# Local attention: one unit for both heads in two PSUM banks, instead of one unit per head in one bank

**Trace summary.** The page is one execution under the profiler, slowest core; times in us unless marked ns, Lnnn a source line. Parts: engine busy times, 40 slices in busy tenths (PEclk is TensorE's granted clock), DMA queues, the critical chain, the costliest instruction groups (busy, mean ns, idle before and its releaser), DMA issues.

```text
span 2383.9 us, 32658 instructions; the slowest of 8 cores (2369.3 to 2383.9 us)
## 1 busy us (share of the span) xinstructions
PE 2139.0 (90%) x11008; PEld 861.9 (36%) x11008; DVE 970.0 (41%) x1550; ACT 912.0 (38%) x1301; POOL 666.6 (28%) x973
## 2 busy tenths in 40 slices
PE   3998899998997887899999998988888999999995
PEld 1432222322442332344444443433332444444442
DVE  1313433323874555422432211774565222534326
ACT  0135667778573434412121121754444211222200
POOL 1021111102353246422121101542545342224203
PEclk8998999999995788899999999985887999999998
DMA  9040010104303000177214421112000495039301
GB/s 200 19 71 1 1 36 1 36 1 75 103 18 54 1 1 1 19 116 116 40 27 77 74 36 36 36 18 36 1 1 1 80 169 96 16 48 164 80 9 71
DMA packets 65453, 118.58 MB, mean 50 GB/s; under 512 B 7420, under 2 KB 9596, under 8 KB 65296
## 3 DMA queue, kind: packets, MB, share of 16 engines
q0 software_dynamic: 46576, 82.85, 22.3%
q1 hardware_dynamic: 18720, 33.65, 4.6%
HBM read 173.79 MB, written 16.78 MB: 80 GB/s over the span
## 4 chain that ended last, share of the span: by engine, by line
PE 77%; DVE 7%; issue 6%; ACT 5%; POOL 3%; DMA 2%; SPq 1%; DVEq 0%; ACTq 0%; POOLq 0%
PE PS L1391 13%; PE PS L1335 13%; PE PS L1337 13%; PE PS L390 5%; PE PS L694 3%; PE PS L370 3%; PE PS L295 3%; PE PS L303 2%; PE PS L903 2%; PE PS L237 2%; PE PS L727 2%; PE PS L231 2%; PE PS L1164 2%; ACT AR L560 2%; PE PS L928 1%
## 5 line engine op out<-in xcount | busy, mean ns | idle before, releaser
L1335 PE MATMUL PS<-AR 128*128 128x512 bf16 (+1 forms) x1408 | 537.1, 381 | 5.3 <-DVE AR L1444 5.3
L1337 PE MATMUL PS<-AR 128*128 128x512 bf16 (+1 forms) x1408 | 536.7, 381 | 0.0
L1391 PE MATMUL PS<-AR 128*128 128x512 bf16 (+1 forms) x1408 | 318.8, 380 | 7.5 <-DVE AR L1444 7.5
L1444 DVE SCALAR_TENSOR_TENSOR AR<-PS,FBIA,AR 128x512 bf16<-128x512 f32 (+1 forms) x176 | 131.9, 750 | 472.6 <-ACT AR L1416 472.6
L560 ACT ACTIVATE AR<-PS 128x1024 bf16<-128x1024 f32 (+1 forms) x320 | 270.4, 902 | 126.1 <-PE PS L370 124.5
L1416 ACT ACTIVATE AR<-PS,FBIA 128x512 bf16<-128x512 f32 (+1 forms) x176 | 120.7, 687 | 485.2 <-PE PS L1337 485.1
L1237 ACT ACTIVATE AR<-PS 128x1024 bf16<-128x1024 f32 x144 | 143.8, 999 | 257.0 <-PE PS L1142 256.6
L1568 POOL DMA_DIRECT2D AR<-fw1p x176 | 94.7, 546 | 440.2 <-PE PS L1337 439.3
L1391 PEld LDWEIGHTS PS<-AR 128*128 128x128 bf16 (+1 forms) x1408 | 134.1, 98 | 193.8 <-issue 44.8
L1335 PEld LDWEIGHTS PS<-AR 128*128 128x128 bf16 (+1 forms) x1408 | 138.6, 98 | 176.7 <-issue 13.6
L1337 PEld LDWEIGHTS PS<-AR 128*128 128x128 bf16 (+1 forms) x1408 | 138.6, 98 | 166.7 <-issue 3.3
(11 more groups left out here) (140 smaller groups left out, 2841.5 us busy)
## 6 DMA issues: line engine op xcount, KB each, us to landing
AR<-fw1p POOLq DMA_DIRECT2D x176, 256.0 KB, 5.5
AR<-fw POOLq DMA_DIRECT2D x42, 256.0 KB, 7.1
XT<-xt SPq DMA_DIRECT2D x32, 256.0 KB, 19.2
xin_spill<-XT SPq DMA_DIRECT2D x32, 256.0 KB, 4.4
AR<-rot SPq DMA_DIRECT2D x32, 256.0 KB, 4.8
XT<-xin_spill POOLq DMA_DIRECT2D x32, 256.0 KB, 8.5
out_xt<-XT SPq DMA_DIRECT2D x32, 256.0 KB, 2.5
AR<-wkvT POOLq DMA_DIRECT2D x16, 256.0 KB, 25.0
```

The costliest lines, as they stand in the source:

```text
L1335: pe.matmul(out=bank(e, ch, 0, 512, 0, hcs), lhsT=e.w1(c, 0)[:, dc * 128:dc * 128 + hcs], rhs=e.h2n(ch, dc), start=(dc == 0), stop=(dc == ...
L1337: i = pe.matmul(out=bank(e, 2 + ch, 0, 512, 0, hcs), lhsT=e.w1(c, 1)[:, dc * 128:dc * 128 + hcs], rhs=e.h2n(ch, dc), start=(dc == 0), stop ...
L1391: i = pe.matmul(out=bank(e, 4 + j % 2), lhsT=e.w2(c)[0:HCS[c], j % 8 * 128:j % 8 * 128 + 128], rhs=e.u(c)[0:HCS[c], j // 8 * 512:j // 8 * ...
L1444: dve.scalar_tensor_tensor(out=e.u(c)[0:hcs, ch * 512:(ch + 1) * 512], in0=bank(e, ch, 0, 512, 0, hcs), scalar=e.B1A(l, c)[0:hcs, 0:1], in ...
```

**Timings so far.**

| quantity | value |
|---|---|
| median of the timed runs | 2386.95 us |
| profiled execution, its own time | 2385.82 us |
| span of its slowest core (8 cores: 2369.3 to 2383.9 us) | 2383.9 us |
| TensorE busy over the span | 2139.0 us, 90% |
| VectorE, ScalarE, GpSimd busy | 970.0, 912.0, 666.6 us |
| mean granted TensorE clock of that core | 0.922 of full speed |
| local attention, layer 0 | about 724 to 990 us of the span |
| local attention, layer 1 | about 1588 to 1857 us of the span |

**Computes.**

```python
bq = q.reshape(b, h, w, WINDOW, d) * QK_SCALE          # WINDOW = 512, d = 64
bk, bv = (look_around(bk), look_around(bv))            # the window before and the own one
sim = jnp.einsum('bhwid,bhwjd->bhwij', bq, bk)
mask = (i < j) | (i > j + WINDOW) | (j == -1)
sim = jnp.where(mask, -jnp.finfo(sim.dtype).max, sim)
attn = jax.nn.softmax(sim, axis=-1)                    # needs the maximum of each row
out = jnp.einsum('bhwij,bhwjd->bhwid', attn, bv)
x = x + o @ wo                                         # INNER = 512 to 1024
h = shift_token(x); mu, var = ...; h = (h - mu) / jnp.sqrt(var + 1e-05) * lg + lb
```

**Change tried.**

- The units of the maxima take both heads of the pair at once, one head in each of banks 6 and 7, and their matmuls alternate between the heads. VectorE reduces both banks in one instruction.
- For windows 1 to 3, four units `back` (the 512 keys before a query tile, their first 128 masked) and one unit `own` (four diagonal blocks for both heads) stand in place of four units `cut` and eight units `mid`. For window 0, four units `max` stand in place of eight.
- A unit `wo` makes two output tiles, one in each bank, and VectorE adds both to the residual in one instruction.
- All units use banks 6 and 7 together, so each waits for the reader of the unit just ahead (`unit_before`). The scores keep their two pairs of banks.
- Beside this, three buffers instead of two serve the first half of the layer norm's application, ScalarE's last operation of it comes one step later, and TensorE waits for the last two units ahead of the MLP instead of within it. The mask constants are rearranged to suit (not shown).

```diff
...
@@ -166,9 +166,9 @@
 
     e.lnw = lambda c, dc: (
         (ar[:, o_x + dc * 1024: o_x + dc * 1024 + 512], ar[:, o_x + dc * 1024 + 512: o_x + dc * 1024 + 1024]) if c == 0
-        else (e.h2n(1, dc), ar[:, o_z + 5120 + dc * 512: o_z + 5632 + dc * 512] if dc < 4 else e.oT(dc - 4)[:, 0:512])
+        else (e.h2n(1, dc), ar[:, o_z + 6144 + dc * 512: o_z + 6656 + dc * 512] if dc < 4 else e.oT(dc - 4)[:, 0:512])
         if c == 1 else e.lnx[dc % 2])
-    e.TR = lambda c, dc: (ar[:, o_z + 3072 + dc % 2 * 1024: o_z + 4096 + dc % 2 * 1024].bitcast(F32) if c < 2
+    e.TR = lambda c, dc: (ar[:, o_z + 3072 + dc % 3 * 1024: o_z + 4096 + dc % 3 * 1024].bitcast(F32) if c < 2
                           else (e.NUM, e.RDN)[dc % 2])
 
     e.zw = lambda c, dc: e.lnx[dc % 2] if c < 3 else (e.h2n(0, dc), e.h2n(1, dc))
@@ -181,8 +181,18 @@
     return e.xt[:, dc * T + c0: dc * T + c0 + n]
 
 
+def xs2(e, dc, c0, n=512):
+
+    return e.xt[:, dc * T:(dc + 2) * T].rearrange("p (d t) -> p d t", d=2)[:, :, c0:c0 + n]
+
+
 def bank(e, i, c0=0, c1=512, p0=0, p1=128):
     return e.ps[p0:p1, i * 512 + c0: i * 512 + c1]
+
+
+def bank2(e, i, c1=512):
+
+    return e.ps[:, i * 512:(i + 2) * 512].rearrange("p (b c) -> p b c", b=2)[:, :, 0:c1]
 
 
 
...
@@ -860,9 +871,8 @@
 
 
     if WP[n][0] == 0:
-        return [("max", n, side, r) for r in range(4) for side in range(2)] + [("row", n, 0, 0)]
-    return ([("cut", n, side, r) for r in (0, 2) for side in range(2)] +
-            [("mid", n, side, r) for r in range(4) for side in range(2)] + [("row", n, 0, 0)])
+        return [("max", n, 0, r) for r in range(4)] + [("row", n, 0, 0)]
+    return [("back", n, 0, r) for r in range(4)] + [("own", n, 0, 0), ("row", n, 0, 0)]
 
 
 def unit_table():
@@ -884,7 +894,7 @@
             at = slots if u in row else i * slots // len(units)
             table[s0 + at // 2][at % 2].append(u)
             number[u] = j
-            j += 2 if u[0] == "sums" else 1
+            j += 1
     return table, number
 
 
@@ -892,9 +902,22 @@
 UNIT_AT = {j: u for u, j in NUMBER.items()}
 
 
+def unit_bank(j):
+
+    return 6
+
+
+def unit_before(j):
+
+    return j - 1 if j > 0 else None
+
+
+def score_bank(s):
+    return 2 * (s % 2)
+
+
 def wait_unit(eng, e, l, j):
 
-    j = j if j in UNIT_AT else j - 1
     eng.wait_ge(*e.g.on("unit_row" if UNIT_AT[j][0] == "row" else "unit_out", l, j))
 
 
@@ -909,31 +932,40 @@
     g = e.g
     kind, a, b, r = u
     j = NUMBER[u]
-    bk = 6 + j % 2
-    if j > 1:
-        wait_unit(pe, e, l, j - 2)
+    bk = unit_bank(j)
+    if unit_before(j) is not None:
+        wait_unit(pe, e, l, unit_before(j))
+    elif j == 0:
+        pe.wait_ge(*g.on("fv_out", l, 15))
     else:
-        pe.wait_ge(*g.on("fv_out", l, 14 + j))
-    if kind in ("max", "mid", "cut"):
+        pe.wait_ge(*g.on("p_log", l, 31))
+    if kind in ("max", "back", "own"):
         w, hp = WP[a]
         ti = 4 * w + r
-        ks, qs = e.kTf(hp)[b * 64:b * 64 + 64, :], e.qT(hp)[b * 64:b * 64 + 64, :]
+        halves = [(bk + side, e.kTf(hp)[side * 64:side * 64 + 64, :], e.qT(hp)[side * 64:side * 64 + 64, :])
+                  for side in range(2)]
         if hp == 0 and u == max_units(a)[0]:
             pe.wait_ge(*g.on("p_fin", l, 8 * w + 7))
     if kind == "max":
-        pe.matmul(out=bank(e, bk, 0, r * 128 + 128), lhsT=qs[:, ti * 128:(ti + 1) * 128], rhs=ks[:, 0:r * 128 + 128],
-                  start=True, stop=False)
-        i = pe.matmul(out=bank(e, bk, r * 128, r * 128 + 128), lhsT=e.IDENT, rhs=e.MTF, start=False, stop=True)
-    elif kind == "mid":
-        i = pe.matmul(out=bank(e, bk, 0, 384), lhsT=qs[:, ti * 128:(ti + 1) * 128], rhs=ks[:, ti * 128 - 384:ti * 128],
-                      start=True, stop=True)
-    elif kind == "cut":
+        for at, ks, qs in halves:
+            pe.matmul(out=bank(e, at, 0, r * 128 + 128), lhsT=qs[:, ti * 128:(ti + 1) * 128],
+                      rhs=ks[:, 0:r * 128 + 128], start=True, stop=False)
+        for at, ks, qs in halves:
+            i = pe.matmul(out=bank(e, at, r * 128, r * 128 + 128), lhsT=e.IDENT, rhs=e.MTF, start=False, stop=True)
+    elif kind == "back":
+        for at, ks, qs in halves:
+            pe.matmul(out=bank(e, at), lhsT=qs[:, ti * 128:(ti + 1) * 128], rhs=ks[:, ti * 128 - 512:ti * 128],
+                      start=True, stop=False)
+        for at, ks, qs in halves:
+            i = pe.matmul(out=bank(e, at, 0, 128), lhsT=e.IDENT, rhs=e.MTB, start=False, stop=True)
+    elif kind == "own":
         for q in range(4):
-            tq = ti + q // 2
-            tk = tq - 4 if q % 2 == 0 else tq
-            pe.matmul(out=bank(e, bk, q * 128, q * 128 + 128), lhsT=qs[:, tq * 128:(tq + 1) * 128],
-                      rhs=ks[:, tk * 128:(tk + 1) * 128], start=(q == 0), stop=False)
-        i = pe.matmul(out=bank(e, bk), lhsT=e.IDENT, rhs=e.MCUT, start=False, stop=True)
+            t = slice((4 * w + q) * 128, (4 * w + q + 1) * 128)
+            for at, ks, qs in halves:
+                pe.matmul(out=bank(e, at, q * 128, q * 128 + 128), lhsT=qs[:, t], rhs=ks[:, t], start=(q == 0),
+                          stop=False)
+        for at, ks, qs in halves:
+            i = pe.matmul(out=bank(e, at), lhsT=e.IDENT, rhs=e.MOWN, start=False, stop=True)
     elif kind == "row":
         pe.wait_ge(*g.on("nm_in", l, a))
         for q in range(4):
@@ -943,13 +975,13 @@
             pe.wait_ge(*g.on("fo_out", l, 4 * a + 3))
             if a == 0:
                 pe.wait_ge(*g.on("fwo", l))
-        i = pe_fwo(pe, e, a, b, bk)
+        for d in range(2):
+            i = pe_fwo(pe, e, a, b + d, bk + d)
     else:
-        wait_unit(pe, e, l, j - 1)
         for s in range(2):
             for dc in range(DC):
                 pe.wait_ge(*g.on("fa_square" if s else "fa_cast", l, a, dc))
-                i = pe.matmul(out=bank(e, 13 - bk if s else bk), lhsT=e.OND, rhs=e.lnw(a, dc)[s], start=(dc == 0),
+                i = pe.matmul(out=bank(e, bk + s), lhsT=e.OND, rhs=e.lnw(a, dc)[s], start=(dc == 0),
                               stop=(dc == DC - 1))
     i.then_inc(*g.done("unit_mm", l, j))
 
...
@@ -1131,7 +1164,7 @@
         tj = 4 * w + tp
         for side in range(2):
             h = slice(side * 64, side * 64 + 64)
-            pe.matmul(out=bank(e, 2 * (s % 2) + side, c0, c0 + q1 - q0), lhsT=e.kTf(hp)[h, tj * 128:(tj + 1) * 128],
+            pe.matmul(out=bank(e, score_bank(s) + side, c0, c0 + q1 - q0), lhsT=e.kTf(hp)[h, tj * 128:(tj + 1) * 128],
                       rhs=e.qT(hp)[h, w * 512 + q0:w * 512 + q1], start=(tp, q0, q1, c0) == parts(n, k)[0], stop=False)
     if k == 0:
         pe.wait_ge(*g.on("unit_row", l, NUMBER[("row", n, 0, 0)]))
...
@@ -1175,7 +1208,7 @@
 
 def early_units(k):
 
-    return max_units(0)[2 * (k - 28):2 * (k - 27)] if k > 27 else []
+    return max_units(0)[k - 28:k - 27] if k > 27 else []
 
 
 def pe_attention(pe, e, l):
@@ -1235,7 +1268,7 @@
         if s == 2:
             act.wait_ge(*g.on("p_fin", l, 31))
         act.activation(out=e.ptF(s).rearrange("p (h c) -> p h c", h=2)[:, :, c0:512],
-                       in_=bank(e, 2 * (s % 2), 0, 1024).rearrange("p (h c) -> p h c", h=2)[:, :, c0:512],
+                       in_=bank(e, score_bank(s), 0, 1024).rearrange("p (h c) -> p h c", h=2)[:, :, c0:512],
                        func=AF.Exp).then_inc(*g.done("fp_exp", l, s))
         if s > 0:
             for u in UNITS[s - 1][0] + UNITS[s - 1][1]:
@@ -1247,9 +1280,10 @@
             act_f_rden(act, e, l, n - 1)
         if rows_at(n, k) is not None:
             act_fa_rstd(act, e, l, rows_at(n, k))
-        c, dcs = apply_at(*FSTEPS[s - 1]) if s > 0 else (0, ())
+        c, dcs = apply_at(*FSTEPS[s - 2]) if s > 1 else (0, ())
         for dc in dcs:
             act_fa_h2(act, e, l, c, dc)
+    act_fa_h2(act, e, l, 1, 6)
     act_fo_num(act, e, l, 15)
     act_f_den(act, e, l, 15)
     act_f_rden(act, e, l, 15)
...
```

The VectorE side, shortened; `bank2` (above) spans both banks:

```diff
-    bk = 6 + j % 2
+    bk = unit_bank(j)
...
+    mx = e.MX.rearrange("p (s r) -> p s r", s=2)
     if kind == "max":
...
+        dve.tensor_reduce(out=mx[:, :, r], in_=bank2(e, bk, r * 128 + 128), axis=AX.X, op=ALU.max).then_inc(
+            *g.done("unit_out", l, j))
+    elif kind == "back":
+        dve.tensor_reduce(out=mx[:, :, r], in_=bank2(e, bk), axis=AX.X, op=ALU.max).then_inc(*g.done("unit_out", l, j))
+    elif kind == "own":
+        dve.tensor_reduce(out=e.MXL, in_=bank(e, bk, 0, 1024).rearrange("p (t c) -> p t c", t=8), axis=AX.X,
                           op=ALU.max).then_inc(*g.done("unit_out", l, j))
...
     elif kind == "wo":
...
+        x = xs2(e, b, a * 512)
+        dve.tensor_tensor(out=x, in0=x, in1=bank2(e, bk), op=ALU.add).then_inc(*g.done("unit_out", l, j))
```

(50 more changed lines are left out.)

**Forecast.** The prediction took TensorE to bound the stages in which the change acts. From 2387 us it took 34 us of matmuls and added 17 us of waiting: 2370 us, between 2343 and 2396 us, with chance 0.87 of staying within 2%.

**Effect.** The edit cost 1.9% of the run time.

The kernel got slower: 2432.51 us against 2387.09 us, a ratio of 1.0189 with a 95% interval of 1.0166 to 1.0212, some 45 us. The forecast was 2370 us, faster by 17 us. Some executions of every kernel here take some per cent longer, with a lower granted clock on the cores of one die; the ratios leave those out.

The account below looks back on a forecast made before the run.

Parts of the forecast that it names:

- The heads' matmuls run side by side: Maxima, both layers: paired 512-column matmuls take 0.38 us together; saves 26 us in windows 1 to 3, 8 in window 0.
- A reduction of 1024 columns takes about 1.2 us: VectorE's reduction of both banks: 1.2 us, judged from 0.56 us for 384 columns and 0.69 us for 512.
- One pair of banks adds 0.7 us of idle time for each head pair: TensorE in attention: waiting for the reduction just ahead adds 0.7 us to 3.2 us idle, 17 us over 24 pairs.
- three waits of 0.6 us and half a microsecond at the row copy: Per head pair: 1.2 us reductions against 0.6 us of other work at three close neighbours; row-copy wait met half a microsecond earlier.
- The sum: Whole kernel: 2387 us less 34 us saved on matmuls plus 17 us of added waiting gives 2370 us.
- The strongest way to the other side: Serial chain of units bounds: 2 us more idle for each of 24 pairs, clock longer at 0.5; 2405 us, no own chance.

**Why the prediction was wrong.**

**What made the kernel slower.** All units of the local attention (the maxima of the next head pair, the row into which they are transposed, the output projection and the sums of the layer norm) go through one pair of PSUM banks, and each now waits for the reader of the unit just ahead, mostly VectorE's reduction of 1.23 us over both banks. In the attention of layer 0 TensorE's waits for VectorE grew from 19.4 to 49.0 us and those for the row copy from 16.5 to 25.4 us; its idle time grew by 34.8 us, while its work shrank by 13.0 us, and layer 1 is alike. When the reductions read a quarter of the columns, the changed kernel took 2353 us, 79 us less, and TensorE idled 22 us less in each layer's attention. When the reductions of the kernel before were shortened in the same way, it gained 18 us, and TensorE's idle time stayed within a microsecond. With short reductions in both, the change loses nothing any more (a gain of 11 to 22 us in place of a loss of 45). That is the main cause, shown by taking it away on both sides.

**The second part.** The unit behind the row needs both banks, and ScalarE copied the row out of them only after the next exponential of 1.0 us. With the copy moved ahead of it the changed kernel took 2380 us, 52 us less; the kernel before gained some 36 us by the same move. So about 16 us of the loss came from the row copy, and the larger part of that wait had been there all along. With the output projection's units split into single ones again the changed kernel took 12 us less by the fastest runs. The parts overlap and don't simply add up.

**What the clock adds.** Neither of the first two gains is waiting alone. The short reductions took 35.6 us off layer 0's attention, 22.0 us of it idle time and 13.6 us shorter matmuls, as the granted clock rose from 0.76 to 0.81; the early row copy took 13.7 and 10.7 us, and the clock was 0.81 as well. So the 79 and the 52 us are larger than the waits that they removed.

**Step by step:**

- *The heads' matmuls run side by side, 26 us in windows 1 to 3 and 8 us in window 0.* Right in kind: a pair of 512-column matmuls takes 0.39 us. The sum came near by luck. TensorE's busy time fell by 26.6 us over both layers, but in windows 1 to 3 by only 3.5 us of the 26, as the clock there fell from 0.83 to 0.79, and in window 0 by 23 us where 8 were forecast, as the clock there rose from 0.50 to 0.60 and 0.64.
- *A reduction of 1024 columns takes about 1.2 us.* Right: 1.226 us.
- *One pair of banks adds 0.7 us of idle time for each head pair, 17 us.* This is the step that failed. The idle time of both layers grew by 69.5 us, four times as much: by 2.2 us for each of the 24 head pairs of windows 1 to 3 (39.4 to 65.4 us in a layer) and by 17.6 us in window 0, for which the forecast had added nothing. Its own parts, three waits of 0.6 us and half a microsecond at the row copy, make 2.3 us for a head pair. It lowered them to 0.7 us, with no other reason than that TensorE idled 3.2 us there already. But only 6.4 of the 47.7 us of idle time in layer 0 had been ended by a reduction; waits for ScalarE and GpSimd made up 26.9 us before and 33.5 us after, and did not give way to the new ones. Two more things were left out. The projection units join the same queue: eight of them waited 6.6 us for the reduction ahead of them in layer 0, and their own addition holds the banks for another 1.22 us. And the row is itself a unit with a reader on ScalarE, so the first unit behind it stood still for up to 1.9 us, with the value products of that step stuck behind it in TensorE's order.
- *The sum.* With what was measured it is 2387 - 27 + 70 = 2430 us, against 2432.5 us.
- *The strongest way to the other side, 2405 us.* The mechanism named there, the serial chain of units as the bound with 2 us more idle time for each of 24 head pairs, is the one that came, at 2.2 us in windows 1 to 3, and window 0 came on top. No chance of its own was given for it. The other half of it, a clock that stays at 0.5 for longer, did not come: in layer 0's attention it was 0.76 on average before and after, lower in windows 1 to 3 and higher in window 0.

The length of a reader could be priced from the rows; what it delayed could not be read from its own wait alone. The chain to walk was unit, reader, next unit: 0.4 us of matmuls, 1.23 us of reading and the signals between them make about 2 us for each unit, while half a step of scores or value products fills 0.6 us of that.

A page bears on this: the Trainium skill, "TensorEngine Tiling (Array Packing)", section "PSUM Bottleneck", says that packing the array speeds up TensorE but not the emptying of PSUM, and that after a fourfold speedup the copies out may become the bottleneck. The trace agrees, already with two heads side by side: TensorE's busy time in layer 0's attention fell by 13.0 us, VectorE's reading of the packed result took 1.23 us each, and the time went to waiting for it.

**What stays open.** With single-head units in the changed kernel's slots the waits for VectorE fell to 7.2 us in layer 0, but the granted clock fell to 0.71 and the kernel was still 1.6% slower than before. So that run does not show what the buffers alone are worth. Why the clock rose with shorter waits in some runs and fell in others is not settled. Short reductions and an early row copy together, and a second pair of banks for joint units, were not tried.

**What to carry to other kernels.**

When a change makes a work unit larger and takes its second buffer away, price the full loop of unit, reader and next unit, and compare it with the other work that stands between two units in the same engine's order; the saved matmul time counts only if that other work covers the reader. Waits in the profile before are no credit against new ones unless the change removes what they wait for: 2.3 us a head pair, worked out and then lowered to 0.7, was measured as 2.2. A reader queued behind a long operation of its engine (here the row copy behind an exponential) is worth moving first: three moved lines took 1.5% off the kernel before.

**What the runs showed of the hardware that was not expected.**

Taking waits away from TensorE gave a higher clock in some runs and a lower one in others. All numbers are of layer 0's attention. With the joined units TensorE was busy 71% of it (203.5 of 286.0 us) at a granted clock of 0.76. With shorter reductions it was busy 76% (189.9 of 250.4 us) at 0.81, and with the row copied earlier 74% (192.8 of 261.5 us) at 0.81. With single-head units in the same slots it was busy 88% (243.5 of 277.4 us), but at 0.71, and with single-head units of the maxima alone 87% (266.9 of 307.5 us) at 0.64. The kernel before had 82% at 0.76. So the share of busy time alone does not tell the clock. Two stretches of the run with single-head units (core 1) show the same: TensorE is busy for some 18 of 20 us in both, at 1.2 GHz in the first and at 2.4 GHz in the second.

```profile
760.00:780.00 20.00, 18.57 (x84) 5.84 (x83) 9.88 (x15) 5.76 (x8) 3.25 (x6) 0.50 0.00 1
820.00:840.00 20.00, 18.20 (x130) 7.00 (x129) 11.72 (x19) 10.51 (x14) 7.11 (x14) 1.00 0.00 1
```

What sets the clock here was not settled by these runs.
